# Two load queues exchanged, one subtraction regrouped and three memsets moved, in a two-layer adapter kernel

**Trace summary.** The page is one execution under the profiler, slowest core; times in us unless marked ns, Lnnn a source line. Parts: engine busy times, 40 slices in busy tenths (PEclk is TensorE's granted clock), DMA queues, the critical chain, the costliest instruction groups (busy, mean ns, idle before and its releaser), DMA issues.

```text
span 67.5 us, 1171 instructions
## 1 busy us (share of the span) xinstructions
PE 62.8 (93%) x390; PEld 55.2 (82%) x390; DVE 44.6 (66%) x181; ACT 32.0 (47%) x70; POOL 7.9 (12%) x23
## 2 busy tenths in 40 slices
PE   5987999999999999999999999999999999998920
PEld 5965999969988996897879999878998998885810
DVE  4106884996195696959779906899588869576220
ACT  0707993941899998369200006103010325585630
POOL 5500000800021079600000000000000000000000
PEclk9999999999999999999999999999999999999999
DMA  0999999999991000000000000000000000447584
GB/s 0 199 403 364 386 331 288 284 436 382 281 231 24 0 0 0 5 0 0 10 0 0 0 0 5 0 0 0 0 0 0 0 0 10 155 155 278 193 307 159
DMA packets 7346, 8.25 MB, mean 122 GB/s; under 512 B 4052, under 2 KB 4312, under 8 KB 7212
## 3 DMA queue, kind: packets, MB, share of 16 engines
q1 hardware_dynamic: 6908, 7.52, 35.3%
q10 hardware_dynamic: 432, 0.66, 2.6%
HBM read 6.07 MB, written 2.10 MB: 121 GB/s over the span
## 4 chain that ended last, share of the span: by engine, by line
PE 83%; DMA 7%; DVE 3%; issue 1%; ACTq 1%; ACT 1%; DVEq 0%
PE c L890 16%; PE t L792 8%; PE w L804 7%; PE w L810 7%; PE c L792 7%; DMA x_sb<-in_x_dram 7%; PE w L814 7%; PE c L900 3%; PE c L814 3%; PE c L804 3%; PE c L810 3%; PE c L859 3%; PE w L916 2%; PE c L916 2%; PE w L928 1%; PE w L986 1%
## 5 line engine op out<-in xcount | busy, mean ns | idle before, releaser
L890 PE MATMUL c<-Q,xT 128*128 128x204 f32 x64 | 11.9, 337 | 0.0
L890 PEld LDWEIGHTS c<-Q,xT 128*128 128x128 f32 x64 | 10.9, 190 | 0.1
L355 ACT ACTIVATE expd<-shifted 128x32 f32<-128x32 f32 (+2 forms) x8 | 1.8, 220 | 10.5 <-DVE shifted L634 7.6
L506 DVE TENSOR_TENSOR xTs_lo<-c,xTs_hi 128x512 fp32r<-128x512 f32 x7 | 4.5, 682 | 2.3 <-ACT xTs_hi L368 2.3
L654 DVE SCALAR_TENSOR_TENSOR gated<-picked,inv,c 128x128 f32<-128x128 f32 x16 | 4.6, 343 | 0.1
L368 ACT CAST xTs_hi<-c 128x512 fp32r<-128x512 f32 x7 | 3.8, 599 | 0.7 <-PE c L792 0.7
L395 ACT COPY gatedT<-t 128x256 f32<-128x256 f32 (+1 forms) x3 | 1.3, 444 | 5.7 <-PE t L792 5.7
L844 PE MATMUL w<-const-float32-1.0 128*128 128x128 f32 x14 | 3.3, 430 | 0.8 <-PEq L1059 0.8
L792 PE MATMUL c<-ident,x_sb 128*128 128x128 f32 x28 | 3.6, 274 | 0.4 <-DMA x_sb<-in_x_dram 0.4
L374 ACT COPY xT<-c 128x512 f32<-128x512 f32 x7 | 3.7, 665 | 0.0
L667 DVE SCALAR_TENSOR_TENSOR xT<-w,bcol,xT 128x512 f32<-128x512 f32 x4 | 3.0, 749 | 1.0 <-PE w L814 1.0
(11 more groups left out here) (178 smaller groups left out, 157.9 us busy)
## 6 DMA issues: line engine op xcount, KB each, us to landing
out_dram<-x_sb SPq DMA_DIRECT2D x7, 256.0 KB, 2.1
f0W_sb<-in_L_ffn_W_base_dram SPq DMA_DIRECT2D x1, 1024.0 KB, 6.9
c1W_sb<-in_L_cond_W_dram SPq DMA_DIRECT2D x1, 1024.0 KB, 9.0
x_sb<-in_x_dram SPq DMA_DIRECT2D x3, 256.0 KB, 4.9
x_sb<-in_x_dram SPq DMA_DIRECT2D x1, 768.0 KB, 6.7
x_sb<-in_x_dram ACTq DMA_DIRECT2D x2, 256.0 KB, 4.3
c0B_sb<-in_L_cond_B_dram SPq DMA_DIRECT2D x1, 256.0 KB, 3.6
c0A_sb<-in_L_cond_A_dram SPq DMA_DIRECT2D x1, 256.0 KB, 8.1
```

The source lines that it names most:

```text
L506: return nc.vector.tensor_tensor(lo, full, hi.bitcast(F32), ALU.subtract).then_inc(lo_ready, 1)
L890: last = nc.tensor.matmul(cbank[i // TPB][:, o:o + NQ], xT[:, c, i * P:(i + 1) * P], Q[:, c, :], start=(c == 0 and i % TPB == 0), stop=(c ...
```

**Starting point.**

- median of 3 runs: 69.47 us (69.13 to 69.48)
- profiled execution: 69.31 us, its span 67.5 us
- PE busy: 62.8 us (93% of the span)
- DVE busy: 44.6 us (66%)
- ACT busy: 32.0 us (47%)
- POOL busy: 7.9 us (12%)
- granted PE clock: full in all 40 slices
- chain that ended last: PE 83%, DMA 7%, DVE 3%

**Task.**

```python
x = x + _L0_ffn_ref(_L0_cond_ref(x, L0_cond_A, L0_cond_B, itok_B_3_7), L0_ffn_W_base, L0_ffn_b_base, ...)
x = x + _L1_ffn_ref(_L1_cond_ref(x, itok_B_0_7, L1_cond_W, L1_cond_Wr, L1_cond_A, L1_cond_B), L1_ffn_A, ...)

# _L0_cond_ref: B_sel = B[adapter_ids]; A_sel = A[adapter_ids]
Bx = jnp.einsum('bni,bri->bnr', x, B_sel)
out = jnp.einsum('bnr,bor->bno', Bx, A_sel)
# _L0_ffn_ref
h = jnp.einsum('nd,erd->ner', x_flat, A)
hw = h * combine[:, :, None]              # combine: softmax over the top 2 of 8 experts
expert_out = jnp.einsum('ner,eor->no', hw, B) * SCALING
out = x_flat @ W_base.T + b_base + expert_out
```

**Modification.** Tile 1 of x is loaded by SyncE's queue, in the place that tile 2 had there, and tile 2 by ScalarE's queue, in the place of tile 1. The low part of c0A is made in two subtractions of 256 columns instead of four of 128, and after the second chunk of f0W instead of after the third; PE's waits count halves. Three memsets that VectorE did first are done by GpSimd after its constants.

```diff
@@ block.sync
             sp.dma_start(c0B_sb[:, :], er_rows(c0B)).then_inc(ld["c0B"], 16)
-            sp.dma_start(x_sb[:, 2, :], x_tok[:, 2, :]).then_inc(ld["x2"], 16)
+            sp.dma_start(x_sb[:, 1, :], x_tok[:, 1, :]).then_inc(ld["x1"], 16)
             sp.dma_start(x_sb[:, 3, :], x_tok[:, 3, :]).then_inc(ld["x3"], 16)
@@ block.gpsimd, after at_least
+            nc.gpsimd.memset(best[:, :, :, :], ABSENT).then_inc(listed_made, 1)
+            nc.gpsimd.memset(listed[:, :, :], ABSENT).then_inc(listed_made, 1)
+            pool.wait_ge(listed_made, 2)
+            nc.gpsimd.memset(f1BT_lo_upper[ER4:P, :].bitcast(F32), 0.0).then_inc(upper_cleared, 1)
+            pool.wait_ge(upper_cleared, 1)
@@ block.scalar
             act.dma_start(x_sb[:, 0, :], x_tok[:, 0, :]).then_inc(ld["x0"], 16)
-            act.dma_start(x_sb[:, 1, :], x_tok[:, 1, :]).then_inc(ld["x1"], 16)
+            act.dma_start(x_sb[:, 2, :], x_tok[:, 2, :]).then_inc(ld["x2"], 16)
@@ block.vector
-            nc.vector.memset(best[:, :, :, :], ABSENT).then_inc(listed_made, 1)
-            nc.vector.memset(listed[:, :, :], ABSENT).then_inc(listed_made, 1)
             nc.vector.memset(ids_f[:, :], 0.0).then_inc(setup_step, 1)
-            nc.vector.memset(f1BT_lo_upper[ER4:P, :].bitcast(F32), 0.0).then_inc(upper_cleared, 1)
...
             for j in range(C):
-                if j == C - 1:
-                    for k in range(C):
-                        dve.wait_ge(c0A_hi_made, k + 1)
-                        nc.vector.tensor_tensor(c0A_split[1][:, k, :, :], c0A_sb[:, :, k, :], c0A_split[0][:, k, :, :].bitcast(F32),
-                                                ALU.subtract).then_inc(c0A_lo_made, 1)
+                if j == TPB:
+                    for h in range(TPB):
+                        k = slice(h * TPB, (h + 1) * TPB)
+                        dve.wait_ge(c0A_hi_made, (h + 1) * TPB)
+                        nc.vector.tensor_tensor(c0A_split[1][:, k, :, :], c0A_sb[:, :, k, :].rearrange("p e j r -> p j e r"),
+                                                c0A_split[0][:, k, :, :].bitcast(F32), ALU.subtract).then_inc(c0A_lo_made, 1)
                 f0W_low(j)
@@ block.tensor, split_products
                     if a_lo == "c0A":
-                        pe.wait_ge(c0A_lo_made, c + 1)
+                        pe.wait_ge(c0A_lo_made, c // TPB + 1)
```

**Outcome.** Change in run time: -0.62%.

The kernel after takes 69.05 us (median of 21 runs, 68.70 to 69.69) against 69.48 us before (21 runs, 69.12 to 70.13). The ratio is 0.9938, with a 95% interval of 0.9915 to 0.9962: 0.43 us faster, between 0.26 and 0.59.

What follows compares the result with a forecast made beforehand. The prediction took TensorE to bound the kernel, running its fixed list almost without a gap from the first tile of x on. It forecast 69.47 - 0.3 - 0.27 = 68.9 us, with a range of 68.45 to 69.4.

Steps and rivals of the forecast that it cites:

- 0.3 us from tile 1: At TensorE's start: tile 1 of x lands sooner on SyncE's queue, recovering 0.3 us of 0.44 us idle time.
- 0.27 us from the low part of c0A: In the L810 sweep: low part made sooner, so TensorE's wait for its first piece goes and 0.27 us is recovered.
- The memsets lie off the path on both engines.: At the start: moving the memsets gains nothing, as VectorE and GpSimd idle for microseconds after them.
- a chain of compute: After the loads: the rest is compute in sequence, so both gains, 0.3 and 0.27 us, should reach the end.
- Later loads have slack.: Loads after the two places changed: they have slack, so both gains, 0.3 and 0.27 us, should reach the end.
- The slower case: At the start: late tile 1, c0B or tile 3 costs TensorE 0.3 us, 69.5 us; slower by over 0.5% given 0.06.

**Why the time was forecast rightly and its cause was not.**

**The time.** Forecast were 68.9 us, within 68.45 to 69.4, and faster; measured were 69.05, ratio 0.9938. That the number holds is luck: its two terms, 0.3 us from tile 1 of x and 0.27 us from the low part of c0A, don't make it up. With the pause described below put back, the whole change is worth 0.04 us, at most 0.35, and not 0.57; something the forecast had called worthless paid.

**The main cause is a pause of VectorE near the end, which went because VectorE's list of instructions became shorter.** Before, VectorE stood idle for 0.47 us ahead of the comparison that picks the last experts, and TensorE waited behind it: 0.83 us from the start of its last transposes of x to that of those of the mixed tiles, 0.49 after. The kernel after has 176 VectorE instructions in place of 181. Moving the three memsets alone gave ratio 0.9939 (0.9918 to 0.9959), all of the change's 0.9938. With three one-column memsets of an unused tile put in their place the kernel took 69.67 us against 69.57 (1.0020, 0.9987 to 1.0053), and with five such added to the full change 69.53 against 69.57 (0.9988, 0.9949 to 1.0027). The pause was there in all four traces with 181 instructions, 0.47 or 0.48 us long, and in none of the four with 179, 178 and 176. Why a list of 181 has it there is open.

**"The memsets lie off the path on both engines."** Their work does, as the idle microseconds behind them show. Their number doesn't. This is the step that failed most: the end of the kernel was taken as "a chain of compute" and not looked at, though the chain of waits listed 0.41 us of "issue" there, and VectorE's comparison stood behind its releaser with nothing that held it.

**"0.3 us from tile 1."** The landing was forecast well: on SyncE's queue tile 1 landed 4.2 to 4.3 us after its issue in four traces, on ScalarE's 4.4 to 4.7 in four, and no trace with the exchange waits for it. (The shortest load, 3.8 us, from which the lower bound of its landing came, was tile 0's on ScalarE's queue; the one in the new place had taken 4.4.) What failed is that this reaches the end. The exchange alone took 69.44 us against 69.55 (0.9986, 0.9963 to 1.0010), so at most 0.26 us. The wait of 0.44 us depends on when TensorE's clock rises. In three of the four traces with the queues as before the record of the granted clock begins at 3.59 to 4.35 us, the transposes of tile 0 took 272 ns, and TensorE waited 0.44 to 0.65 us for tile 1. In the fourth, and in all four with the exchange, it begins at 5.87 to 6.86 us, those transposes took 421 ns, and TensorE came to tile 1 only at 5.66 to 5.92, when the tile had landed (5.7 in the one without the exchange). There is then little wait to save (0.2 us, from 5.66 to the landing at 5.89 in the trace before, at most), and the product of c0A and f0W (M1) began at 13.03 to 13.36 with the exchange and at 12.91 to 13.18 without it. No trace has both the exchange and an early clock, so what the exchange is worth in such an execution isn't shown. Even there the next load is near: f0W released TensorE at 10.39 in one trace, against a start at 10.49 before.

**"0.27 us from the low part of c0A."** Made sooner alone, with the pause gone too, the kernel gained 0.32 us (0.17 to 0.48); since the pause alone is worth 0.34 us on TensorE, little or nothing is left for this part. The sweep of M1 that reads the low part took 1.07 us in place of 1.20, but the sweep ahead of it 1.34 in place of 0.93, in an execution in which c0A's high part began at 12.50 and not at 12.06. And the second half, moved sooner, ran beside GpSimd's copy of c0A and took 0.80 us, the first 0.48. With c0A loaded earlier the sweep did come down to 0.92: the size was read rightly, the wait behind it was left out.

**"Later loads have slack."** Wrong for c0A, and the reason why the low part paid nothing. The trace before had its high part begin at 12.06, the earliest of the seven traces with that order of loads; the others have 12.24 to 13.06, and TensorE comes to M1 near 13.0. With c0A loaded ahead of tile 4, on top of the change, its high part began at 10.94, the three sweeps took 0.92, 0.92 and 0.91 us, and the kernel took 68.74 us against 69.55 (0.9873), 0.45 us better than the change itself.

**The other side.** The slower case named was a later landing of tile 1, c0B or tile 3, for 69.5 us. None of them was waited for longer. The load that mattered was c0A's, and the exchange did not delay it: its high part began at 12.24, 12.64 and 12.76 with the exchange and at 12.06, 12.50, 12.77 and 13.06 without.

**What to carry to other kernels.**

Before a small gain is put down to the line that was changed, put back the number of instructions with empty ones: if the time goes back with them, the gain is one of position in an engine's list. Look in the trace for a place where an engine idles behind a releaser that was long done; such a pause can be on the path 60 us after the edit that moves it. A wait of 0.4 us at the head, read from one execution, is a sample: it depends on when the load landed and on when TensorE's clock rose, so compare the durations of like instructions there before two traces are compared. And one freed wait helps only up to the next load that is late: look at how much slack the next two have, and move the order of the loads first.

**What the runs showed of the hardware.**

- VectorE stood idle for 0.47 or 0.48 us at one and the same instruction in all four kernels with 181 VectorE instructions, and for none of it with two, three or five fewer, whatever they did. That it is the number and not the work is shown. What stops the engine is not, nor what a list of more than 181 or of 180 would do. In none of the eight traces does an instruction packet start in the DMA records between 58.3 and 62.0 us; the nearest ones, at 56.0 to 56.7 and 62.1 to 62.7 us, are there with the pause and without it. The Trainium skill, "Runtime: NRT & Kernel Launch", section "Instruction fetch mechanics", says that a sequencer streams its instructions in blocks of 256 and that crossing from one to the next is "mostly hidden". A place tied to a count fits such a crossing, and 0.34 us of TensorE's time would then be one that isn't hidden, but no run here shows a block's edge.
- c0A's four low pieces of 128 columns took 0.89 us where GpSimd was idle, and 1.34 us beside GpSimd's copy from 13.71 on (the memsets alone moved). The two halves took 0.48 and 0.80 us with GpSimd's rounding of c0A beside the first and its copy beside the second, and 0.75 us together where GpSimd had finished. The Trainium skill, "SBUF — State Buffer", section "Who interferes with whom", says that a VectorE instruction with two SBUF inputs contends with a GpSimd instruction that reads SBUF; these pieces have two such inputs, and the traces agree.
- The transposes of tile 0 took 421 ns each in five of eight traces (the four with the queues exchanged, and one without) and 272 ns in the other three, 213 and 109 ns from start to start. In each trace the record of the granted clock begins, at the upper level, where the durations fall: at 5.87, 6.36, 6.68, 6.70 and 6.86 us in the five, at 3.59, 4.24 and 4.35 us in the three. What TensorE had done did not decide it: the exchange alone and the low part alone had the same seven warming products and began the transposes of c0B at 3.93 and 3.94 us, and the clock rose at 6.70 us in one and at 4.24 in the other. That also speaks against the exchange as the cause. The Trainium skill, "TensorE: Matmul & The Clock Gate", section "What's actually happening", has an array that begins at 1.2 GHz and is raised to 2.4, at a point that varies from run to run; the traces agree.
